# First gather layer: four buffers for the spread records, three for the degrees' one-hots, and wider lags between the steps of a batch

## The edit

The rows', lanes' and spread buffers go from 2 to 4, the degrees' one-hots from 2 to 3 (the third waits once for the gather table to be written, which is written out of the same space). For a batch at item i, VectorE's steps stay at i and i + 1. ScalarE's scaling moves from i to i + 3, TensorE's sum from i + 3 to i + 6, and the copy out of a finished group from i + 4 to i + 8. The degrees' product of column j moves from item j + 1 to j + 3, and `tile_hots` from the fifth to the seventh item of eight.

```diff
--- before.py
+++ after.py
@@ -171,7 +171,6 @@
     ones_e = view(C, tail + 3200, EC, BF16)
     scan_e = view(C, tail + 6144, EC)
     pos_e = view(C, tail + 9280, EC)
-    lo_hot = view(C, tail + 12040, 4 * P).rearrange("p (n c) -> p n c", c=2 * P)
     lo_tmp = view(C, tail + 14088, 2 * P)
     neg_lo = view(R, 4 * RING * AW, EC)
     row_of = posr[:, 0:EC // 2].bitcast(BF16)
@@ -198,9 +197,13 @@
     tile_hot = space(8192, 2 * HOTS * T).rearrange("p (b c t) -> p b c t", b=2, c=HOTS)
     deg_parts = space(20932, 2 * P)
     own = space(11328, T * NGRP).rearrange("p (t g) -> p t g", g=NGRP)
-    row_hot = space(34816, 2 * GC * P).rearrange("p (b c k) -> p b c k", b=2, c=GC)
-    lane_hot = [space(at, GC * LO).rearrange("p (c k) -> p c k", c=GC) for at in (38912, 49152)]
-    spread = space(39936, 2 * GC * LO * 2).rearrange("p (b c k r) -> p b c k r", b=2, c=GC, r=2)
+    BUFS = 4
+    row_hot = space(11328, BUFS * GC * P).rearrange("p (b c k) -> p b c k", b=BUFS, c=GC)
+    lane_hot = space(19520, BUFS * GC * LO).rearrange("p (b c k) -> p b c k", b=BUFS, c=GC)
+    spread = space(34816, BUFS * GC * LO * 2).rearrange("p (b c k r) -> p b c k r", b=BUFS, c=GC, r=2)
+    lo_hot = [view(C, tail + 12040, 2 * P), view(C, tail + 13064, 2 * P), space(47104, 2 * P)]
+    LO_BUFS, DEG_LAG = len(lo_hot), 3
+    SCALE_LAG, SUM_LAG, MERGE_LAG = 3, 6, 8
     merged_rows = space(44032, 2 * LO * 2).rearrange("p (b w) -> p b w", b=2)
     late_rows = space(31232, 3 * LO * 2).rearrange("p (b w) -> p b w", b=3)
     total, first, first_row, rows, row0, gap, gap_rise, base = [space(45056 + 196 * n, T, parts=NGRP) for n in range(8)]
@@ -1003,24 +1006,24 @@
     def spread_rows(b):
         cols = batch_columns(b)
         n = cols.stop - cols.start
-        if b >= 2:
-            v.wait_ge(spread_summed, b - 1)
-        v.tensor_tensor(row_hot[:, b % 2, 0:n, :], iota[:, :].unsqueeze(1).broadcast_to([P, n, P]),
+        if b >= BUFS:
+            v.wait_ge(spread_summed, b - BUFS + 1)
+        v.tensor_tensor(row_hot[:, b % BUFS, 0:n, :], iota[:, :].unsqueeze(1).broadcast_to([P, n, P]),
                         row_of[:, cols].unsqueeze(2).broadcast_to([P, n, P]), ALU.is_equal)
 
     def spread_lanes(b):
         cols = batch_columns(b)
         n = cols.stop - cols.start
-        if b >= 2:
-            v.wait_ge(spread_scaled, b - 1)
-        lane = lane_hot[b % 2]
+        if b >= BUFS:
+            v.wait_ge(spread_scaled, b - BUFS + 1)
+        lane = lane_hot[:, b % BUFS]
         v.tensor_tensor(lane[:, 0:n, :], iota[:, 0:LO].unsqueeze(1).broadcast_to([P, n, LO]),
                         lane_of[:, cols].unsqueeze(2).broadcast_to([P, n, LO]), ALU.is_equal).then_inc(spread_made, 1)
         a = by_scalar(b)
         if a < n:
             v.wait_ge(spread_made, lanes_count(b))
             rest = slice(cols.start + a, cols.stop)
-            v.tensor_tensor(spread[:, b % 2, a:n, :, :], lane[:, a:n, :].unsqueeze(3).broadcast_to([P, n - a, LO, 2]),
+            v.tensor_tensor(spread[:, b % BUFS, a:n, :, :], lane[:, a:n, :].unsqueeze(3).broadcast_to([P, n - a, LO, 2]),
                             rec1[:, rest, :].unsqueeze(2).broadcast_to([P, n - a, LO, 2]), ALU.mult).then_inc(spread_made, 1)
 
 
@@ -1035,11 +1038,11 @@
 
     def scale_edges(b):
         s.wait_ge(spread_made, lanes_count(b))
-        if b >= 2:
-            s.wait_ge(spread_summed, b - 1)
+        if b >= BUFS:
+            s.wait_ge(spread_summed, b - BUFS + 1)
         for c in range(by_scalar(b)):
             for r in range(2):
-                last = s.activation(spread[:, b % 2, c, :, r], lane_hot[b % 2][:, c, :], ACT.Copy,
+                last = s.activation(spread[:, b % BUFS, c, :, r], lane_hot[:, b % BUFS, c, :], ACT.Copy,
                                     scale=rec1[:, b * GC + c, r:r + 1])
         last.then_inc(spread_scaled, 1)
 
@@ -1053,8 +1056,8 @@
             if before >= 1:
                 m.wait_ge(rows_merged, before)
         for c in range(cols.stop - cols.start):
-            last = m.matmul(group_bank(n)[:, 0:2 * LO], lhsT=row_hot[:, b % 2, c, :],
-                            rhs=spread[:, b % 2, c, :, :].rearrange("p k r -> p (k r)"),
+            last = m.matmul(group_bank(n)[:, 0:2 * LO], lhsT=row_hot[:, b % BUFS, c, :],
+                            rhs=spread[:, b % BUFS, c, :, :].rearrange("p k r -> p (k r)"),
                             start=b % GB == 0 and c == 0, stop=cols.start + c == min(EC, (n + 1) * GW1) - 1)
         last.then_inc(spread_summed, 1)
 
@@ -1065,7 +1068,7 @@
         s.activation(merged_rows[:, n % 2, :], group_bank(n)[:, 0:2 * LO], ACT.Copy).then_inc(rows_merged, 1)
 
     def beside_first_vector(i):
-        if i % HOTS == 4 and (i // HOTS + 1) * HOTS < EC:
+        if i % HOTS == 6 and (i // HOTS + 1) * HOTS < EC:
             tile_hots(i // HOTS + 1)
         if i % COUNT_EVERY == 0 and i // COUNT_EVERY < T:
             count_sources(i // COUNT_EVERY)
@@ -1118,22 +1121,24 @@
             s.activation(lo_tmp[:, i % 2 * P:(i % 2 + 1) * P], iota[:, :], ACT.Abs, bias=neg_lo[:, i:i + 1]).then_inc(lo_abs, 1)
             if i % 2:
                 s.wait_ge(lo_abs, i + 1)
-                if k >= 2:
-                    s.wait_ge(deg_done, k - 1)
-                s.activation(lo_hot[:, k % 2, :], lo_tmp, ACT.Relu, bias=1.0, scale=-1.0).then_inc(lo_done, 1)
-        for b in batches_due(i):
+                if k >= LO_BUFS:
+                    s.wait_ge(deg_done, k - LO_BUFS + 1)
+                if k == LO_BUFS - 1:
+                    s.wait_ge(table_written, TABLE)
+                s.activation(lo_hot[k % LO_BUFS], lo_tmp, ACT.Relu, bias=1.0, scale=-1.0).then_inc(lo_done, 1)
+        for b in batches_due(i - SCALE_LAG):
             scale_edges(b)
-        for n in group_ends_due(i - 4):
+        for n in group_ends_due(i - MERGE_LAG):
             merge_rows(n)
 
     def beside_first_tensor(i):
-        j = i - 1
+        j = i - DEG_LAG
         if 0 <= j < EC and j % 2:
             c = j % HOTS - 1
             m.wait_ge(lo_done, j // 2 + 1)
             m.wait_ge(hi_done, j // HOTS + 1)
             m.matmul(bank[7][0:2 * T, 0:2 * P], lhsT=tile_hot[:, j // HOTS % 2, c:c + 2, :].rearrange("p c t -> p (c t)"),
-                     rhs=lo_hot[:, j // 2 % 2, :], start=j == 1, stop=j == EC - 1).then_inc(deg_done, 1)
+                     rhs=lo_hot[j // 2 % LO_BUFS], start=j == 1, stop=j == EC - 1).then_inc(deg_done, 1)
         if i >= 4 and (i - 4) % COUNT_EVERY == 0 and (i - 4) // COUNT_EVERY < T:
             tile_total_tensor((i - 4) // COUNT_EVERY)
         at = i - SUMS_AT
@@ -1142,7 +1147,7 @@
         for q in range(len(CASTS)):
             if at == CASTS_AT[q] + 4:
                 cast_tensor(q)
-        for b in batches_due(i - 3):
+        for b in batches_due(i - SUM_LAG):
             sum_spread(b)
```

## What the kernel has to compute

```python
edge_index = jnp.stack([src, dst])            # 100000 edges, 6250 nodes, sorted by dst; x is (6250, 256) f32
x = x + _L0_gnn_ref(_layernorm(x), src, dst, ...)           # mean over incoming edges, batch norm, relu
x = x + _L0_ffn_ref(_layernorm(x)[None], ...)[0]            # gelu, 8 experts of 1024, top 1
x = x + _L1_gnn_ref(_layernorm(x), edge_index, edge_weight, ...)   # normed graph convolution, MLP
x = x + _L1_ffn_ref(_layernorm(x)[None], ...)[0]            # 8 experts of 512, top 2
...
# the part that the change touches stands beside the sums of the first layer:
sums = jax.ops.segment_sum(feat_src[src], dst, num_segments=n)
# and what it prepares for the third:
deg = jax.ops.segment_sum(ew_sl, row_sl, num_segments=N)    # row = src
h7 = jax.ops.segment_sum(xw[col_sl] * norm[:, None], row_sl, num_segments=N) + b
```

## Where the time went without the edit

| | |
|---|---|
| time, median of 3 runs | 3841.53 us (3836.86 to 3842.07) |
| the profiled execution's own time | 3842.21 us |
| its span | 3840.5 us |
| busy share of the span | PE 76%, DVE 62%, ACT 35%, POOL 58% |
| gathers of the first layer | 830, the last begun at 1377.7 us |

### Profiler output for the unedited kernel

The page is one execution under the profiler, slowest core; times in us unless marked ns, Lnnn a source line. Parts: engine busy times, 40 slices in busy tenths (PEclk is TensorE's granted clock), DMA queues, the critical chain, the costliest instruction groups (busy, mean ns, idle before and its releaser), DMA issues.

```text
span 3840.5 us, 50070 instructions
## 1 busy us (share of the span) xinstructions
PE 2903.7 (76%) x13577; PEld 2122.0 (55%) x13577; DVE 2398.6 (62%) x6175; ACT 1327.1 (35%) x3355; POOL 2231.4 (58%) x2178
## 2 busy tenths in 40 slices
PE   7677766777777778997886666666666766679999
PEld 5344444666665664555775344444443444469998
DVE  6676777777777777656555555555555555554443
ACT  6344555666565554441111011110010111134554
POOL 3766676666666644403555666666666666536666
PEclk9888888889899989998998777787777777889999
DMA  6332233223232335534554333333333433523443
GB/s 191 92 88 84 85 91 89 84 84 89 84 89 84 89 93 152 157 140 135 165 170 147 101 114 108 113 112 111 112 114 112 116 112 114 89 57 59 69 68 60
DMA packets 209866, 405.73 MB, mean 106 GB/s; under 512 B 48293, under 2 KB 131838, under 8 KB 209328
## 3 DMA queue, kind: packets, MB, share of 16 engines
q0 software_dynamic: 124624, 303.07, 30.4%
q1 hardware_dynamic: 83136, 97.49, 7.7%
q10 hardware_dynamic: 1824, 1.84, 0.2%
HBM read 316.98 MB, written 88.96 MB: 106 GB/s over the span
## 4 chain that ended last, share of the span: by engine, by line
PE 53%; issue 17%; DVE 15%; another core or an unknown queue 7%; ACT 5%; DVEq 2%; POOL 1%; DMA 1%; ACTq 0%; POOLq 0%
PE bank L802 16%; PE bank L2297 5%; DVE acc_or_weights L762 5%; PE bank L1886 5%; PE bank L2306 5%; PE bank L1598 4%; PE bank L1361 4%; PE bank L1135 4%; PE bank L1056 3%; PE bank L2048 2%; ACT normed L1042 2%; ACT acc_or_weights L1118 1%; ACT acc_or_weights L1123 1%; POOL ring_or_weights L816 1%
## 5 line engine op out<-in xcount | busy, mean ns | idle before, releaser
L816 POOL DMA_INDIRECT ring_or_weights<-gather_table,item_other_node x830 | 858.2, 1034 | 438.8 <-issue 216.2
L762 DVE TENSOR_TENSOR acc_or_weights<-bank,acc_or_weights 128x257 f32 (+1 forms) x1660 | 700.8, 422 | 586.7 <-PE bank L802 256.9
L816 POOL DMA_INDIRECT ring_or_weights<-scaled_and_whole_rows,item_other_node x830 | 789.8, 952 | 476.3 <-issue 242.2
L802 PE MATMUL bank<-ring_or_weights 128*128 128x256 f32 x1660 | 632.8, 502 | 427.6 <-DVE acc_or_weights L762 199.0
L802 PEld LDWEIGHTS bank<-ring_or_weights 128*128 128x128 f32 x1660 | 341.3, 239 | 674.2 <-issue 627.3
L802 PE MATMUL bank<-ring_or_weights,normed 128*128 128x257 f32 x1660 | 540.4, 433 | 138.5 <-issue 77.1
L802 PEld LDWEIGHTS bank<-ring_or_weights,normed 128*128 128x128 f32 x1660 | 320.6, 214 | 246.9 <-issue 193.4
L1135 PE MATMUL bank<-acc_or_weights,normed 128*98 128x256 f32 x782 | 283.4, 448 | 207.3 <-ACT acc_or_weights L1123 148.2
L1042 ACT ACTIVATE normed<-normed,edge_records_by_src 128x64 f32<-128x64 f32 x784 | 209.2, 341 | 279.6 <-DVE normed L1017 212.7
L2040 ACT ACTIVATE normed<-bank,bias_columns 128x256 f32<-128x256 f32 (+1 forms) x50 | 20.8, 466 | 822.9 <-PE bank L2048 522.0
L1135 PEld LDWEIGHTS bank<-acc_or_weights,normed 128*98 128x98 f32 x782 | 128.2, 186 | 312.5 <-ACT acc_or_weights L1123 210.5
(11 more groups left out here) (362 smaller groups left out, 4509.3 us busy)
## 6 DMA issues: line engine op xcount, KB each, us to landing
hidden_rows<-normed SPq DMA_DIRECT2D x49, 512.0 KB
ring_or_weights<-gather_table,item_other_node POOLq DMA_INDIRECT x830
ring_or_weights<-scaled_and_whole_rows,item_other_node POOLq DMA_INDIRECT x830
acc_or_weights<-in_L_ffn_Wd SPq DMA_DIRECT2D x8, 1024.0 KB
acc_or_weights<-in_L_ffn_W SPq DMA_DIRECT2D x16, 512.0 KB
hidden_rows<-x_rows SPq DMA_DIRECT2D x7, 896.0 KB
gather_table<-normed SPq DMA_DIRECT2D x24, 258.0 KB
normed<-scaled_and_whole_rows SPq DMA_DIRECT2D x24, 256.0 KB
```

Source lines behind the costliest of these rows:

```text
L762: v.tensor_tensor(into, bank[i % nbank][:, 0:width], into, ALU.add).then_inc(added, 1)
L802: m.matmul(bank[i % nbank][:, 0:width], lhsT=hot, rhs=ring[:, i % RING, 0:width], start=True, stop=True).then_inc(sum_made, 1)
L816: g.indirect_dma_start(ring[:, i % RING, 0:D], None, table, IndirectOffsetOnAxis(ap=gidx[:, i:i + 1], axis=0)).then_inc(ring_in[i % RING], 16)
```

## Measured

Run time went down by 1.3%.

The changed kernel took 3795.31 us (median of 6 runs, 3785.48 to 3798.93) against 3841.8 us before on the same chip. The ratio is 0.987, with a 95% interval of 0.985 to 0.989: 46.5 us less. The profiled execution took 3794.34 us, its span is 3792.6 us.

What follows compares the result with a forecast made beforehand. The prediction took a ring of waits among ScalarE, TensorE and VectorE, no engine being full, to bound the first gather layer. Saving 0.18 us times 448 items, 81 us, plus some 3 us earlier, gave 3758 us, range 3718 to 3805.

Steps and rivals of the forecast that it cites:

- a ring of waits over three engines: First gather layer, items 366 to 829: ScalarE waits for lanes (161.8 us), TensorE for one-hots (105.6), VectorE for spread buffers (78.3).
- The change takes no work away; no engine is full.: First gather layer, 700 to 1300 us: of 1.62 us an item, TensorE and VectorE each work 1.24; their work stays.
- ScalarE's waits then no longer reach TensorE, and VectorE's wait for a buffer goes.: First gather layer, second part: TensorE's 105.6 us before one-hots and VectorE's 78.3 us before spread buffers were to go.
- Items before 366 give some 3 us.: First gather layer, before item 366: perhaps 3 us gained, as only 2.8 us of TensorE's waits are for one-hots.
- All later stages only shift.: Everything after the first gather layer was to start earlier, with no gain or loss of its own.
- The new pace is 1.44 us.: First gather layer, items 366 to 829: 1.62 falls to 1.44 us an item, 0.18 us times 448 items, 81 us.
- Without batches TensorE waits mostly for data: First gather layer, 200 to 360 us: 109 gathers at 1.47 us each, with TensorE waiting mostly for data.

## Afterwards

### Why the prediction held, and which term was too large

The main cause of the 46.5 us: a ring of waits over three engines was opened. Before, ScalarE waited for VectorE's lanes (161.8 us of the 600 between 700 and 1300 us) with the degrees' one-hots behind it in its queue; TensorE waited for these one-hots (105.6 us); VectorE waited for TensorE's batch sums to free one of two spread buffers (78.3 us). After the change these waits are 30.8 us, none and none. By the starts of the items' matmuls, items 366 to 819 took 731.5 us before and 688.4 us after, 1.615 and 1.520 us an item: 43 us of the gain. The items before 366 gave 6 us more. (The count of gathers between 700 and 1300 us gives nearly the same pace, 1.62 and 1.515.)

That it is a ring, and not one slow link, is shown by opening it at two places. The wider lag of the degrees' product, with a third one-hot buffer, took 0.9915 of the time before by itself (35 us), the batches' buffers and lags took 0.989 by themselves (37 us), and both took 0.987. All the new buffers with the old lags took 0.9953 (18 us), with TensorE still waiting 100 us for one-hots. So the distance between the steps counts more than the buffers.

Point by point:

- "The change takes no work away; no engine is full." Right. VectorE's work was 457.48 / 370 = 1.24 us an item before and 481.78 / 396 = 1.22 after.
- "ScalarE's waits then no longer reach TensorE, and VectorE's wait for a buffer goes." Right: 105.6 and 78.3 us before, no such wait after.
- "Items before 366 give some 3 us." Small, as said, but twice that: in the traces the matmul of item 366 begins 5.7 us earlier, 6.2 when counted from the first one.
- "All later stages only shift." Right within about 3 us: 49.5 us earlier at the last gather of the first layer, 47.9 at the end.
- "The new pace is 1.44 us." This is the mis-sized term. It measured 1.52, so the saving was 0.095 and not 0.18 us an item, and its part of the gain 43 and not 81 us. The predicted 3758 us was 37 us too low. The mechanism was right and the size nearly twice too large; the time fell inside the range, 10 us from its edge, because that reached up to a pace of about 1.54.
- "Without batches TensorE waits mostly for data" (between 200 and 360 us of the kernel before). Wrong. The list of waits calls them "issue", but in the trace all 32 waits of over 0.2 us before an item's matmul, 36.4 us, ended about 0.15 us after VectorE's addition that frees the bank, and in the 107 items whose landing is recorded the gather had landed at least 1.1 us before its matmul.

Why 1.44 was too low. The sum started from the work of the fullest engine, 1.24 us for VectorE and 1.30 for GpSimd, and allowed 0.14 us for everything else. The stretch without batches, 200 to 360 us of the kernel before, already showed more loss, in the tie of TensorE and VectorE and not in the data: VectorE worked only 113.28 / 109 = 1.04 us an item there, and the pace was 1.47.

```profile
DVE acc_or_weights L762 <- remote: 23.1, 9, 5.3
DVE acc_or_weights L762 <- PE bank L802: 9.3, 11, 4.0
```

So VectorE stood 32.4 us before its additions, 0.30 us an item, with no ring of batches at all. Work of 1.24 plus this 0.30 gives 1.54, close to the 1.52 that came; after the change VectorE stands 100.8 us of the 600 before its additions, 0.25 us an item. That the loss had been hidden under the ring's waits and came out when those went is a reading that fits these numbers; no run isolates it.

Neither VectorE's work nor most of TensorE's, nor the banks, nor the grain of GpSimd's waits holds the pace there. A fifth bank between TensorE and VectorE gave nothing (ratio 0.9885). The other edits ran on a chip that was 0.9% faster. There the changed kernel with GpSimd waiting for each ring place by itself had a pace of 1.485 us (ratio 0.986). With 49 us of 482 taken off TensorE the pace was 1.478, with 42 us of 482 taken off VectorE 1.485; these are one run each, with 0.987 and 0.989 of the time before, as with the change alone. The relieved engine mostly waited longer. The gathers' own length was not the aim of any of these edits: it grew from 1048 to 1082 ns in the changed kernel, and with issue (0.27 us) the gathers fill 1.35 of the 1.515 us. But with VectorE relieved they fell to 1011 ns, and the pace stayed. What sets it is not shown.

What can be seen of the loss is a set of standstills in which several engines stop together: TensorE, VectorE and ScalarE are all idle for 44.2 us of the 600 after the change, 9.5 before. The trace of the changed kernel between 739 and 746 us, in order of time (start, length, engine, instruction, idle before it):

```profile
738.35 0.67 PE L805 MATMUL bank<-ring_or_weights,normed 128*128 128x257 f32 x2 [0.19 <-issue]
...
739.71 0.42 DVE L1026 TENSOR_TENSOR normed<-normed,edge_records_by_src 128x256 f32<-128x256 f32 x1
...
741.71 0.95 POOL L819 DMA_INDIRECT ring_or_weights<-gather_table,item_other_node  x1 [0.30 <-issue]
744.95 0.43 DVE L765 TENSOR_TENSOR acc_or_weights<-bank,acc_or_weights 128x257 f32 x1 [4.82 <-remote]
744.96 0.42 ACT L1128 ACTIVATE acc_or_weights<-acc_or_weights 128x256 f32<-128x256 f32 x1 [5.30 <-remote]
...
745.40 0.94 POOL L819 DMA_INDIRECT ring_or_weights<-gather_table,item_other_node  x1 [2.74 <-remote]
...
745.53 1.20 PE L805 MATMUL bank<-ring_or_weights,normed 128*128 128x257 f32 x2 [6.50 <-DVE acc_or_weights L765]
```

By the trace TensorE's last matmul is over at 739.0 us, four sums are ahead of VectorE, and TensorE waits for a bank. Yet VectorE, ScalarE and GpSimd, which all wait for TensorE's signals, are released only from 744.9 us on. The records of the semaphores, which are not complete (1282 of 1660 for the items' sums of both layers), say the same: none of TensorE's from 737.7 to 744.8 us, then four for items, two for degrees and two for batches within 0.35 us. Between 700 and 1300 us of the changed kernel VectorE stood for more than 0.5 us in 56 places, 97.2 us in all, 0.25 us an item, and all of them were before a sum whose matmul was over by the trace. Before the change there are such standstills too, 66 places and 118.0 us, but most are waits for a spread buffer (56 places, 107.1 us; in 34 of them, with 79.9 us, the batch's last matmul had been over for more than 0.5 us), as this one:

```profile
841.68 0.60 PE L802 MATMUL bank<-ring_or_weights,normed 128*128 128x257 f32 x2
...
844.09 0.69 DVE L1008 TENSOR_TENSOR normed<-iota_row,edge_positions 128x512 f32<-128x512 f32 x1 [5.20 <-remote]
```

So part of what the list of waits shows as VectorE's link of the ring was such a standstill already.

The Trainium skill, page "Perfetto Trace Analysis", section "Tensor Engine Instruction (MATMUL, LD_WEIGHTS)", says that the profiler estimates the end of a matmul, and that the semaphore update is pushed only when PSUM has acknowledged the write. In this trace the first addition after the standstill begins 10.7 us behind the shown end of its matmul (734.25 us), which fits a late signal; whether the signal is late or the matmul itself ended later than shown, the trace can't tell. Why it comes so late in these places stays open. Data is not the reason: in the trace the gather of an item had landed over 2 us before its matmul in 99% of the items 380 to 819. The clock is not either: the granted clock was at its upper level, 2.4 GHz, from 697 us on and fell to 1.2 GHz only at 741.6 us, inside the standstill, when TensorE had nothing running. Neither do the packets that load code explain it: of VectorE's 46 idle stretches of over 1 us, 6 have such a packet in them or just before, where instants drawn at random would give some 10.

### What to carry to other kernels

In a loop that several in-order queues share, look in the list of waits for a ring (A waits for B, B for C, C for A), and put the steps of one batch as far apart in items as the buffers allow. Here opening either of two links brought most of the gain (35 and 37 of 46.5 us), so the savings of the links must not be added up. When you forecast the new pace, don't start from the work of the fullest engine alone: add what it stands before the loop's own signals in a stretch of the same loop without the ring. Here that gives 1.24 + 0.30 = 1.54 us against the measured 1.52. It is fitted after the fact to one case, and it depends on which idle time is taken: all of VectorE's idle time in that stretch, (160 - 113.28) / 109 = 0.43 us, would give 1.67. And before a wait called "issue" is read as a wait for data, look in the trace at what ended just before it.

### What the hardware showed beside it

The engines that wait for TensorE can be released late and all at once: eight of its signals are recorded within 0.35 us after 7 us without one, with four matmul results shown as ready. Such standstills cost VectorE 0.25 us an item in the changed kernel. Taking work from TensorE or VectorE left them in place: with TensorE relieved the same count came to 97.9 us of the 600, with VectorE relieved to 133.3 us.

TensorE's mean granted clock was 0.91 before and 0.93 after the change between 700 and 1300 us, where its busy time rose from 459.7 to 482.2 us, and 0.88 when a quarter of its instructions there were left out (1876 instead of 2548, busy 433.2 us).
